# Second attention: eight pairs of output products placed three chunks apart, the last pair of a half moved into the next iteration

## The edit

The pairs of products stand at chunks 8, 11, 14, 17 (second half of the head before) and 24, 27, 29 (first half of this head); the fourth pair of the first half moves from chunk 31 to chunk 0 of the next iteration, ahead of the up steps. The up steps at chunks 3 and 4 move a little, the down steps go from chunks 18 to 22 to chunks 19 to 23, and ScalarE's two steps that take the results out go two chunks later.

```diff
-UP_B = [2, 3, 3, 4, 5, 6, 6, 7]
+UP_B = [2, 2, 3, 3, 5, 6, 6, 7]
-DOWN_B = [18, 18, 19, 20, 20, 21, 22, 22]
-RELU_B, TAKE_Y_B, KEEP_B = [0, 4], 20, 16
+DOWN_B = [19, 20, 20, 21, 21, 22, 22, 23]
+RELU_B, TAKE_Y_B, KEEP_B = [0, 4], 22, 18
...
-PROD_AT = [8, 8, 10, 10, 13, 13, 15, 15], [24, 24, 27, 27, 29, 29, 31, 31]
+PROD_AT = [8, 8, 11, 11, 14, 14, 17, 17], [24, 24, 27, 27, 29, 29]
+PROD_NEXT = 0
...
                     for n, at_c in enumerate(CARRIED):
                         if i1 == 0 and c == at_c:
                             product(0, 0, n)
+                    if i1 is not None and i1 > 0 and c == PROD_NEXT:
+                        for n in range(len(PROD_AT[1]), HALF):
+                            product(i1, 0, n)
                     for n, at_c in enumerate(PROD_AT[0]):
                         if i1 is not None and c == at_c:
                             product(i1, 1, n)
```

## The program it belongs to

```python
def _L0_attn_b_ref(x, Wq, bq, Wk, bk, Wv, bv, temperature):
    q = (x @ Wq + bq).reshape(b, h, dh, t)          # b 2, h 16, dh 16, t 2048
    k = (x @ Wk + bk).reshape(b, h, dh, t)
    v = (x @ Wv + bv).reshape(b, h, dh, t)
    attn = jnp.einsum('bhdt,bhds->bhts', k, v) * temperature
    attn = jax.nn.softmax(attn, axis=-1)
    out = jnp.einsum('bhdt,bhts->bhds', q, attn)
    return out.reshape(b, t, d)
...
x = x + _L0_attn_a_ref(_layernorm(x, axis=-1), ...)
x = x + _L0_ffn_ref(_layernorm(x, axis=-1), L0_ffn_W_fc, L0_ffn_W_proj)
x = x + _L0_attn_b_ref(_layernorm(x, axis=-1), ...)
x = x + _L0_ffn_ref(_layernorm(x, axis=-1), L0_ffn_W_fc, L0_ffn_W_proj)
```

## Where the time went without the edit

| what | value |
|---|---|
| time, median of 3 runs | 2609.05 us (2608.71 to 2610.53) |
| profiled execution, its own time | 2607.01 us |
| span of the profile | 2605.2 us |
| PE busy | 2282.3 us (88%) |
| DVE busy | 2470.2 us (95%) |
| ACT busy | 2313.1 us (89%) |
| POOL busy | 1434.5 us (55%) |
| DVE in `stage_chunk` (L1096), mean of one | 1216 ns |
| PE in `product` (L813), busy | 492.5 us |

### One profiled run, no edit

The page is one execution under the profiler, slowest core; times in us unless marked ns, Lnnn a source line. Parts: engine busy times, 40 slices in busy tenths (PEclk is TensorE's granted clock), DMA queues, the critical chain, the costliest instruction groups (busy, mean ns, idle before and its releaser), DMA issues. The chain is left out here.

```text
span 2605.2 us, 39694 instructions
## 1 busy us (share of the span) xinstructions
PE 2282.3 (88%) x12672; PEld 1100.7 (42%) x12672; DVE 2470.2 (95%) x4455; ACT 2313.1 (89%) x2718; POOL 1434.5 (55%) x2442
## 2 busy tenths in 40 slices
PE   5788888877877787787788999999999999999998
PEld 2244555534443443444342434444443443443444
DVE  5799999999999999999998999999999999999995
ACT  4899989999999999999998999889889889889984
POOL 0147777775666566566654345445545545544545
PEclk8799999999999999999999999999999999999999
DMA  6612222132511111101111111111111111111110
GB/s 210 141 33 77 67 61 73 52 85 57 119 42 45 35 33 45 45 27 41 53 39 54 43 41 47 41 36 50 42 33 50 45 33 46 46 36 42 47 30 17
DMA packets 191191, 140.82 MB, mean 54 GB/s; under 512 B 92419, under 2 KB 177925, under 8 KB 190982
## 3 DMA queue, kind: packets, MB, share of 16 engines
q1 hardware_dynamic: 190662, 137.69, 19.6%
q10 hardware_dynamic: 320, 0.59, 0.1%
HBM read 92.04 MB, written 41.94 MB: 51 GB/s over the span
## 5 line engine op out<-in xcount | busy, mean ns | idle before, releaser
L1096 DVE TENSOR_SCALAR_CACHE_REDUCE big<-score 128x1024 f32<-128x1024 f32 x1952 | 2263.4, 1216 | 50.0 <-PE score L829 40.8
L1347 ACT ACTIVATE big<-big,low 128x2048 f32<-128x2048 f32 x976 | 1948.2, 1998 | 81.3 <-POOL low L1524 79.9
L898 PE MATMUL score<-big,shared 128*128 128x512 bf16 x2048 | 626.2, 399 | 188.7 <-DVE big L1096 139.8
L1524 POOL TENSOR_SCALAR low<-nmax 128x1 f32<-128x1 f32 x976 | 257.5, 264 | 697.8 <-DVE big L1096 661.4
L829 PE MATMUL score<-shared 128*128 128x512 bf16 x2048 | 561.1, 383 | 27.4 <-DVE big L1096 22.8
L813 PE MATMUL bank_g<-big,qw 128*32 128x512 f32 x4096 | 492.5, 599 | 0.0
L898 PEld LDWEIGHTS score<-big,shared 128*128 128x128 bf16 x2048 | 157.8, 99 | 458.5 <-DVE big L1096 318.5
L829 PEld LDWEIGHTS score<-shared 128*128 128x128 bf16 x2048 | 163.2, 98 | 394.3 <-DVE big L1096 268.5
L799 PE MATMUL bank_f<-w_proj_sb,hid 128*128 128x256 f32 x1024 | 274.9, 383 | 37.6 <-ACT hid L1324 37.5
L788 PEld LDWEIGHTS bank_f<-norms,w_fc_sb 128*128 128x128 f32 x2048 | 273.7, 191 | 75.4 <-ACT hid L1324 34.1
L788 PE MATMUL bank_f<-norms,w_fc_sb 128*128 128x128 f32 x2048 | 290.5, 278 | 11.7 <-ACT hid L1324 8.8
(11 more groups left out here) (144 smaller groups left out, 1481.5 us busy)
## 6 DMA issues: line engine op xcount, KB each, us to landing
shared<-q_parts SPq DMA_DIRECT2D x256, 64.0 KB, 2.4
shared<-kb_parts SPq DMA_DIRECT2D x256, 64.0 KB, 2.2
shared<-vb_parts SPq DMA_DIRECT2D x256, 64.0 KB, 2.2
big<-k_parts SPq DMA_DIRECT2D x32, 256.0 KB, 8.7
kb_parts<-pieces SPq DMA_DIRECT2D x96, 64.0 KB, 1.6
vb_parts<-pieces SPq DMA_DIRECT2D x96, 64.0 KB, 1.6
shared<-in_x SPq DMA_DIRECT2D x32, 128.0 KB, 2.4
shared<-v_rows SPq DMA_DIRECT2D x32, 128.0 KB, 2.3
```

The lines of the kernel that those rows point to most:

```text
L898: last = mm(score_a(turn, c)[:, k * BANK:(k + 1) * BANK], qstack[:, par, h, :], head_keys(b, h)[:, col:col + BANK], start=True, stop=True)
L1096: v.tensor_scalar(dst, src, -1.0, INF, ALU.mult, ALU.min, accum_out=top).then_inc(done, 1)
L1347: a.activation(row, row, ACT.Exp, bias=low[:, par, t:t + 1], scale=-1.0, accum_out=esum[:, par, t, 0:1]).then_inc(done, 1)
L1524: g_.tensor_scalar(low[:, par, t:t + 1], nmax[:, par, t, 0:1], nmax[:, par, t, 1:2], -INF, ALU.min, ALU.max) \
```

## Measured

The edit saved 1.2% of the run time.

The change takes 2575.89 us (median of four runs, 2567.85 to 2579.89) against 2609.12 us before in the same comparison: a ratio of 0.9875, 95% interval 0.9862 to 0.9887, that is 33 us less. The profiled execution took 2579.89 us, the slowest of the four, with a span of 2578.1 us against 2605.2.

The account below looks back on a forecast made before the run. VectorE was taken to bound the second attention, waiting 1.2 us an iteration for scores; leaving 0.3 saves 0.9 us over about 31 iterations, 28 us: 2609 - 28 = 2581 us, between 2570 and 2599.

Parts of the forecast that it names:

- VectorE paces this stage, and its only waits are for scores: Second attention, steady stretch: VectorE sets the pace at 38.5 us an iteration and waits only for late TensorE scores, 34.2 us.
- The three waits come from the three places where two pairs stand only two chunks apart: Second attention, chunks 8 to 10, 13 to 15, 29 to 31: close pairs cause waits of 0.25, 0.35 and 0.49 us.
- A pair every three chunks fits: Second attention: a pair every three chunks asks 3.16 us of TensorE against 3.51 of VectorE; every two, 2.73 against 2.34.
- The size: 0.9 us an iteration, 28 us in all: Second attention: 0.9 us of waits saved an iteration, over about 31 iterations 28 us.
- The remainder I left: Second attention, chunks 17 to 24 and 29: 0.3 us of waits an iteration expected to stay.
- The danger: a later sum stalls VectorE at chunk 27: Products taken out later delay VectorE's statistics; 1.2 us stall eats the gain, 1.5 us gives 2618 us; chance of slower 0.05.

## Looking back

### Why the prediction was right

The main cause of the 33 us: three times in each of some 30 iterations of the second attention, VectorE stood still for a score that TensorE had put behind two pairs of output products only two chunks apart. Spacing the pairs by three chunks, with the last one moved into the next iteration, removes these waits; VectorE's listed waits for scores fell from 34.2 us to 1.5 us in the steady stretch and the iteration from 38.51 to 37.44 us.

- **VectorE paces this stage, and its only waits are for scores.** Right for the kernel before; after, the wait for a sum comes in (below). Between 1450 and 2400 us after the change it is busy for 943 of 950 us. TensorE's busy time is as full, 947 us, and does not contradict this. The windows view (us, then busy us and instructions of PE, PEld, DVE, ACT and POOL, granted clock, which is 1.00 in this stretch before the change too, DMA share, GB/s):

```profile
1450.00:2400.00 950.00, 946.81 (x6116) 400.13 (x6116) 943.01 (x1720) 872.83 (x936) 478.59 (x876) 1.00 0.16 43
```

  The Trainium skill's page "Perfetto Trace Analysis", section "Identifying the Most-Contended Engine", calls matmul busy time a poor measure of how close TensorE is to roofline, the most it can do, since matmuls are pipelined. The trace agrees: before the change TensorE came late with 930 of 950 us busy, after it TensorE is in time nearly everywhere with 947.

- **The three waits come from the three places where two pairs stand only two chunks apart.** Right for these three places, and tested part by part. With the up and down steps moved but the products at their old chunks the kernel took 2607.43 us against 2607.68 before, and all three waits stayed. With the products moved and the steps at their old chunks it took 2582.13 us. With only the last pair put back from chunk 0 to chunk 31 it took 2592.52 us, and just one wait of 0.56 us an iteration came back. But the count was short: the pairs at 27 and 29 stood two chunks apart before as well, so there were four such places for three waits. Behind the pair at 29 VectorE did not wait. Three rows of the timeline there, before the change:

```profile
1827.76 1.19 DVE L1096 TENSOR_SCALAR_CACHE_REDUCE big<-score 128x1024 f32<-128x1024 f32 x1
...
1828.16 1.04 PE L829 MATMUL score<-shared 128*128 128x512 bf16 x4
...
1828.88 1.22 DVE L1096 TENSOR_SCALAR_CACHE_REDUCE big<-score 128x1024 f32<-128x1024 f32 x1
```

  The score began at 1828.16 and VectorE took it at 1828.88, just in time: the scores that VectorE waited for were taken 0.64 to 0.76 us after they began. The next pair, at 31, used up what lead was left. After the change the same two pairs, 27 and 29, cost 0.17 us an iteration. So two pairs two chunks apart shrink TensorE's lead, and a wait comes where none is left. The lead itself is read from the rows; no run varied it alone.

- **A pair every three chunks fits.** Right: pair and three scores go round in 3.43 us where the pairs stand three chunks apart, exactly VectorE's time for three chunks, and no time is lost there. The room is smaller than forecast. The sum put 3.16 us of TensorE against 3.51 of VectorE, but where nothing held TensorE back a pair and three chunks took it 3.25 us (1842.23 to 1845.48 before the change), and VectorE's three chunks take 3.43.

- **The size: 0.9 us an iteration, 28 us in all.** Right within the range, a little low. The term that was mis-sized is the waits themselves. The prediction put them at 1.2 us an iteration, from the total of VectorE's listed waits (34.2 us); the three of one iteration are listed as 0.25, 0.35 and 0.49 us. These numbers leave out the 0.08 us in which VectorE reads out its accumulator while the next chunk would already have begun. From chunk to chunk the three gaps were 0.33, 0.44 and 0.57 us, 1.34 us together. The remainder I left, 0.3 us, was 0.27, after the pairs at 24 and 29 as foreseen. So an iteration without a new wait is 1.07 us shorter. 28 steady iterations should give 30 us by this and gave 25.7 in the profiled pair of executions, which differ by 27 us in all, since the next point took 4.2 back. That 31 times 1.07 us is just the 33 us by which the medians differ is in part chance: it leaves out the new wait, and the times of the change spread over 12 us.

- **The danger: a later sum stalls VectorE at chunk 27.** It came, but small. ScalarE takes the products out two chunks later, eight transfers follow, and GpSimd's sum waits for the last. Median landing is 1.8 us, but up to 4.1 us occurs, and up to 3.3 us before the change. From the start of the taking-out to VectorE's statistics there were 11.18 us before and are 8.64 now, so late transfers that cost nothing before now cost time. A stall of 0.9 us an iteration would have eaten the forecast gain; the 1.2 us that the prediction named count the waits whole, without the 0.3 us that it left over. One stalled iteration, GpSimd and VectorE:

```profile
1890.72 0.73 POOL L1717 TENSOR_TENSOR xin<-x_in,pieces 128x256 f32<-128x256 f32 x1 [1.84 <-issue]
...
1891.48 0.43 DVE L1060 BATCH_NORM_STATS2 st<-xin 128x6 f32<-128x256 f32 x1 [0.67 <-POOL xin L1717]
```

  It happened in 9 of 28 iterations, 5.6 us together. With VectorE's statistics moved two chunks later the wait vanished from the trace, but the median was 2576.41 us against 2575.89, no gain that the runs resolve.

- **What the moved up and down steps are for.** The prediction did not ask. Alone they bring nothing; with the products spaced they are worth 0.14 us an iteration (37.58 against 37.44 us), lost behind the pair at chunk 8. By the rows TensorE comes late to it because the fifth up step waits 0.30 us for ScalarE to take out the first four, when the fourth stands at chunk 4; at chunk 3 the wait is gone. This was not tested by itself.

Of such repeated gaps the Trainium skill, "Perfetto Trace Analysis", section "Optimization Strategy", says that a gap repeating on the engine that should be saturated can mean too few buffers for the next tile. Here the score buffers stayed three and the gaps went: with three buffers what counted was how evenly TensorE's other work lies between the scores. More buffers were not tried.

### What to carry to other kernels

Where one engine paces and another feeds it in program order through a few buffers, compare the feeder's work between two hand-overs with the pacer's time for the same hand-overs, window by window: an average that fits still stalls where the work is bunched. Follow the feeder's lead from window to window too, since a bunch costs nothing as long as some lead is left. A big step that does not fit in one iteration may go into the next, as long as its consumers have room; then look at what else was counting on its old time. Read the waits from start to start of the paced instructions, since numbers in brackets can leave out part of the gap.

### What was not expected of the hardware

The transfers of the products usually land in 1.8 us after issue, in the trace after the change up to 4.1 us and before it up to 3.3 us, so that a chain that is in time by its typical durations was late in 9 of 28 iterations. TensorE's records show it busy for 947 of 950 us at a granted clock of 1.00 in a stretch where VectorE set the pace.
